# Sixteen half units of the dense node layer moved into the attention stage, a search by half pairs, and shorter last chunks

### What does this kernel compute?

```python
h = jnp.maximum(_layernorm(x, axis=-1), 0.0)
# layer 0: attention over the edges
h0 = h @ W
e = jax.nn.leaky_relu((h0 @ att_src)[src] + (h0 @ att_dst)[dst], NEG_SLOPE)
m = jax.ops.segment_max(e, dst, num_segments=N_NODES)
e = jnp.exp(e - m[dst])
denom = jax.ops.segment_sum(e, dst, num_segments=N_NODES)
alpha = e / (denom[dst] + EPS)
x = x + jnp.tanh(jax.ops.segment_sum(alpha[:, None] * h0[src], dst, num_segments=N_NODES) + bias)
# layer 1: messages and node update
n = jnp.maximum(_layernorm(x, axis=-1), 0.0)
msg_input = jnp.concatenate([n[src], n[dst], edge_attr], axis=1)
messages = _gelu(_gelu(msg_input @ W_m1 + b_m1) @ W_m2 + b_m2)
boxes = jax.ops.segment_sum(messages, dst, num_segments=N_NODES)
c = _gelu(jnp.concatenate([n, boxes], axis=1) @ W_c1 + b_c1)
x = x + (n + _gelu(c @ W_c2 + b_c2))
```

### Which lines change?

Of the 50 dense units, 8 are done as 16 half units (1,000 nodes each) in steps 0 to 15 of the attention stage, with buffers, semaphores and PSUM banks 4 to 6 of their own. The dense layer keeps 42 units, 21 trips; its 25 backward scans are spread over them. The search goes half a pair at a time through one PSUM bank, copies the counts out, and is interleaved with the other work. The last chunks hold 3, 1, 1, 1 pairs where they held 3, 2, 1, and the schedule has 28 steps. Some semaphores are merged, and an attention vector is broadcast when it is read.

```diff
-CHUNK_PAIRS = (5, 5, 5, 4, 3, 2, 1)
+CHUNK_PAIRS = (5, 5, 5, 4, 3, 1, 1, 1)
...
-             16: (10,), 17: (11,), 18: (12,), 19: (13,), 20: (14, 15), 21: (16,), 22: (17, 18), 23: (19,),
-             24: (20, 21), 25: (22,), 26: (23,), 27: (24,)}
...
+             16: (10,), 17: (11,), 18: (12,), 19: (13,), 20: (14, 15), 21: (16, 17), 22: (18,), 23: (19, 20),
+             24: (21, 22), 25: (23,), 26: (24,)}
...
-SEARCH_AT = {0: (0, 1), 1: (2, 3), 2: (4, 5), 3: (6, 7), 4: (8, 9), 5: (10, 11), 6: (12,), 7: (13,), 8: (14,),
-             9: (15,), 10: (16,), 11: (17,), 12: (18,), 13: (19,), 14: (20,), 15: (21,), 16: (22,), 17: (23,),
-             18: (24,)}
-STEPS = 29
+SEARCH_AT = {0: (0, 1), 1: (2, 3), 2: (4, 5), 3: (6, 7), 4: (8, 9), 6: (10,), 7: (11,), 8: (12,), 9: (13,),
+             11: (14,), 12: (15,), 13: (16,), 14: (17,), 16: (18, 19), 17: (20, 21), 18: (22, 23), 20: (24,)}
+STEPS = 28
+EARLY = 16
...
+    FIRST = EARLY * UA // UN
+    DENSE = UNITS - FIRST
+    TRIPS = DENSE // 2
...
+        def fills_of(i):
+            return range(PAIRS * i // TRIPS, PAIRS * (i + 1) // TRIPS)
...
+            def search(q, s):
+                half = 2 * q + s
+                dve.wait_ge(key_ps, half + 1)
+                if half >= 1:
+                    dve.wait_ge(found_ok, half)
+                ps = psum[3][0:P, 0:TE * P1].rearrange("p (j d) -> p j d", d=P1)
+                for j in range(TE):
+                    t = TP * q + TE * s + j
+                    dve.scalar_tensor_tensor(out=match[:, j, :], in0=ps[:, j, 0:P], scalar=src_key[:, t:t + 1],
+                                             in1=count_row[:, :], op0=ALU.is_equal, op1=ALU.mult).then_inc(match_ok, 1)
...
+                dve.tensor_copy(counts[:, e], ps[:, :, P]).then_inc(counts_ok, 1)
...
+            def sums_early(d):
...
+                dve.tensor_tensor(x1a[:, :, :], xa[:, :, :], bcast(tanh_bp, [P, TA, D], 1), ALU.add)\
+                    .then_inc(ax1_ok, 1)
...
+                dve.tensor_reduce(a_sum, x1a[:, :, :], AX.X, ALU.add).then_inc(astat_ok, 1)
...
+                dve.scalar_tensor_tensor(out=h1a[:, :, :], in0=bcast(a_sum, [P, TA, D], 2), scalar=-1.0 / D,
+                                         in1=x1a[:, :, :], op0=ALU.mult, op1=ALU.add).then_inc(acen_ok, 1)
...
+            def variance_early(d):
...
+                dve.tensor_reduce(vara[:, :], resa[:, :, :], AX.X, ALU.add).then_inc(avar_ok, 1)
...
+            def normalise_early(d):
...
+                dve.reciprocal(a_rstd, stda[:, :]).then_inc(astat_ok, 1)
...
+                dve.scalar_tensor_tensor(out=h1a[:, :, :], in0=h1a[:, :, :], scalar=0.0,
...
+                dve.tensor_tensor(s1a[:, :, :], x1a[:, :, :], h1a[:, :, :], ALU.add).then_inc(as1_ok, 1)
...
+            def finish_early(d):
...
+                dve.tensor_tensor(resa[:, :, :].rearrange("p j d -> p (j d)"), psum[5][0:P, :],
+                                  s1a[:, :, :].rearrange("p j d -> p (j d)"), ALU.add).then_inc(ares_ok, 1)
...
+            def keys(q, s, chunks_before):
+                half = 2 * q + s
                 pe.wait_ge(side_ok, 2 * (q + 1))
...
+                if half >= 1:
+                    pe.wait_ge(match_ok, TE * half)
+                    pe.wait_ge(counts_ok, half)
...
-            for i in range(PAIRS):
+            for i in range(TRIPS):
                 sums_nodes(i, 0)
...
-                fill_back(i)
+                for k in fills_of(i):
+                    fill_back(k)
```

More of the change, by code:

```diff
@@ L208, in gnn_two_layer_kernel @@
         last_t = two("last_t", [2 * D, UE])
+        xa = sb("xa", [P, TA, D])
+        x1a = sb("x1a", [P, TA, D])
+        h1a = sb("h1a", [P, TA, D])
+        s1a = sb("s1a", [P, TA, D])
+        resa = sb("resa", [P, TA, D])
+        h1at = sb("h1at", [2 * D, UE])
+        c1at = sb("c1at", [HC, 2, UE])
+        g2at = sb("g2at", [2 * D, UE])
+        vara = sb("vara", [P, TA])
+        stda = sb("stda", [P, TA])
         first_phase.close()
@@ L330, in gnn_two_layer_kernel @@
         a_done = sem("a_done")
+        counts_ok = sem("counts_ok")
+        d_xa = sem("d_xa")
+        ax1_ok = sem("ax1_ok")
+        acen_ok = sem("acen_ok")
+        asq_ok = sem("asq_ok")
+        avar_ok = sem("avar_ok")
+        astd_ok = sem("astd_ok")
+        astat_ok = sem("astat_ok")
+        ah1_ok = sem("ah1_ok")
+        as1_ok = sem("as1_ok")
+        aturn_ps = sem("aturn_ps")
+        aturn_ok = sem("aturn_ok")
+        ac1_ps = sem("ac1_ps")
+        ac1_ok = sem("ac1_ok")
+        az2_ps = sem("az2_ps")
+        ag2_ok = sem("ag2_ok")
+        aback_ps = sem("aback_ps")
+        ares_ok = sem("ares_ok")
+        d_ares = sem("d_ares")
         d_xn = sems("d_xn")
@@ L472, in store_decay, with nodes_early, load_early, store_early @@
                     .then_inc(d_decay_out, 16)
+            def nodes_early(dram, d):
+                return dram[d * UA:(d + 1) * UA, :].rearrange("(p j) d -> p j d", j=TA)
+            def load_early(d):
+                if d >= 1:
+                    sp.wait_ge(ax1_ok, d)
+                for a, b in ((0, PM), (PM, P)):
+                    sp.dma_start(xa[a:b, :, :], nodes_early(x, d)[a:b]).then_inc(d_xa, 16)
+            def store_early(d):
+                sp.wait_ge(ares_ok, d + 1)
+                for a, b in ((0, PM), (PM, P)):
+                    sp.dma_start(nodes_early(out, d)[a:b], resa[a:b, :, :]).then_inc(d_ares, 16)
+            load_early(0)
             searches = [q for k in range(STEPS) for q in SEARCH_AT.get(k, ())]
@@ L514, in _ @@
                 sp.wait_ge(d_last[s], 32 * ((PAIRS + 1 - s) // 2))
+            sp.wait_ge(d_ares, 32 * EARLY)
+            sp.sem_inc(a_done)
+            sp.wait_ge(a_done, 4)
+            for s in range(2):
                 load(s, s)
@@ L665, in last_turned, with square_early, root_early, turned_early @@
                     act.wait_ge(d_last[j % 2], 32 * (j // 2))
-                act.activation(last_t[j % 2][:, :], psum[6][:, 0:UE], ACT.Copy).then_inc(lastt_ok, 1)
+                act.activation(last_t[j % 2][:, :], psum[0][:, 0:UE], ACT.Copy).then_inc(lastt_ok, 1)
+            def square_early(d):
+                act.wait_ge(acen_ok, d + 1)
+                if d >= 1:
+                    act.wait_ge(avar_ok, d)
+                    act.wait_ge(d_ares, 32 * (d - 1))
+                act.activation(resa[:, :, :], h1a[:, :, :], ACT.Square, scale=D ** -0.5).then_inc(asq_ok, 1)
+            def root_early(d):
+                act.wait_ge(avar_ok, d + 1)
+                if d >= 1:
+                    act.wait_ge(astat_ok, 2 * d)
+                act.activation(stda[:, :], vara[:, :], ACT.Sqrt, bias=ln_eps[:, 0:1]).then_inc(astd_ok, 1)
+            def turned_early(d):
+                act.wait_ge(aturn_ps, d + 1)
+                if d >= 1:
+                    act.wait_ge(ac1_ps, 2 * d)
+                act.activation(h1at[:, :], psum[4][:, 0:UE], ACT.Copy).then_inc(aturn_ok, 1)
+            def gelu_hidden_early(d):
+                if d >= 1:
+                    act.wait_ge(az2_ps, d)
+                for q in range(2):
+                    act.wait_ge(ac1_ps, 2 * d + q + 1)
+                    act.activation(c1at[:, q, :], psum[5 + q][0:HC, 0:UE], ACT.Gelu, bias=bc1[:, 0:1])\
+                        .then_inc(ac1_ok, 1)
+            def gelu_out_early(d):
+                act.wait_ge(az2_ps, d + 1)
+                if d >= 1:
+                    act.wait_ge(aback_ps, d)
+                act.activation(g2at[:, :], psum[4][:, 0:UE], ACT.Gelu, bias=bc2[:, 0:1]).then_inc(ag2_ok, 1)
             for k in range(STEPS):
                 js, qs = ATTEND_AT.get(k, ()), SEARCH_AT.get(k, ())
+                if 1 <= k <= EARLY:
+                    gelu_out_early(k - 1)
+                if k < EARLY:
+                    square_early(k)
                 if k < PAIRS:
@@ L675, in _ @@
                     square_last(js[0] - 1)
+                if k < EARLY:
+                    root_early(k)
                 if k < PAIRS:
@@ L681, in _ @@
                     exps(chunk_at[k])
+                for q in qs[1:]:
+                    sides(q)
+                if k < EARLY:
+                    turned_early(k)
+                    gelu_hidden_early(k)
                 if js:
@@ L739, in _ @@
                 evacuate(2 * i)
-                more = i < PAIRS - 1
+                more = i < TRIPS - 1
                 gelu_hidden(2 * i, (0, 1, 2, 3))
@@ L966, in finish_edges @@
                 dve.tensor_tensor(logit[:, t], sc[:, :, 0], sc[:, :, 1], ALU.add).then_inc(logit_ok, 1)
[L968 to L980, removed]
+            def search(q, s):
[8 more added lines that the diff above has]
+                                             in1=count_row[:, :], op0=ALU.is_equal, op1=ALU.mult).then_inc(match_ok, 1)
+                e = slice(TE * s, TE * (s + 1))
+                if q >= 1:
+                    dve.wait_ge(place_ok, 3 * q - 2)
```

(135 more changed lines are left out.)

157 lines of the change are left out of this document (81 added, 76 removed).

### What did one profiled run look like?

One profiled execution on the slowest core, in us unless ns is written; L12 is line 12 of the kernel. 1 busy time (PEld: TensorE's weight loads), 2 busy tenths in 40 slices (PEclk: granted clock), 3 DMA queues, 4 the chain that ended last, 5 costly groups with the idle time before them and its releaser, 6 DMA issues.

```text
span 1610.6 us, 14332 instructions
## 1 busy us (share of the span) xinstructions
PE 956.4 (59%) x3843; PEld 540.5 (34%) x3843; DVE 1164.9 (72%) x1700; ACT 784.9 (49%) x1116; POOL 1067.2 (66%) x808
## 2 busy tenths in 40 slices
PE   1545435435353334433888888888888688888800
PEld 1544434435343224331333333333333222222200
DVE  5666677878877769866899999999999455555400
ACT  1122232323322223332666666766767588888700
POOL 7788888888888887008787878686000067877777
PEclk9766655565555555555788888888888799999955
DMA  3222233433333333326566666666553333333211
GB/s 82 58 68 67 65 65 70 93 70 80 72 67 63 71 72 70 65 51 140 125 150 150 155 154 159 156 158 155 140 141 103 92 79 83 84 82 80 55 18 18
DMA packets 138828, 150.04 MB, mean 93 GB/s; under 512 B 104275, under 2 KB 106407, under 8 KB 138750
## 3 DMA queue, kind: packets, MB, share of 16 engines
q1 hardware_dynamic: 100350, 123.36, 30.5%
q0 software_dynamic: 38400, 25.78, 8.9%
HBM read 90.93 MB, written 58.00 MB: 92 GB/s over the span
## 4 chain that ended last, share of the span: by engine, by line
POOL 44%; PE 20%; issue 17%; DVE 10%; ACT 6%; DMA 2%; SPq 0%; DVEq 0%; ACTq 0%; POOLq 0%
POOL out_dram L605 15%; POOL keep L584 15%; POOL keep L581 14%; PE psum_all L1457 7%; PE psum_all L1487 6%; ACT c1t L718 3%; PE psum_all L1476 3%; DVE h1n L1194 2%; DVE n_sum L1190 2%; DVE x1n L1187 2%; ACT n_sq L704 2%; PE psum_all L1467 2%; DMA decay<-decay_dram 1%; PE psum_all L1364 1%; DVE acc L1061 1%
## 5 line engine op out<-in xcount | busy, mean ns | idle before, releaser
L595 POOL DMA_INDIRECT keep<-table,table_i x200 | 311.6, 1558 | 174.0 <-issue 174.0
L605 POOL DMA_INDIRECT out_dram<-keep,last_idx x200 | 240.7, 1204 | 241.6 <-DVE keep L1311 169.7
L584 POOL DMA_INDIRECT keep<-in_x_dram,dst_i x200 | 260.6, 1303 | 61.0 <-issue 61.0
L581 POOL DMA_INDIRECT keep<-in_x_dram,src_i x200 | 253.2, 1266 | 63.6 <-issue 60.7
L1355 PE MATMUL psum_all<-ident,wh 125*65 125x125 f32 x200 | 53.4, 422 | 207.9 <-DVE wh L1048 123.7
L1457 PE MATMUL psum_all<-c1t,wc 96*64 96x500 f32 x400 | 163.1, 812 | 0.6 <-ACT c1t L718 0.6
L1376 PE MATMUL psum_all<-key_diff,side 100*125 100x126 f32 x400 | 116.3, 389 | 69.6 <-ACT side L635 53.4
L1487 PE MATMUL psum_all<-h1t,wc_bh 64*96 64x500 f32 x200 | 118.1, 672 | 60.0 <-ACT c1t L718 60.0
L718 ACT ACTIVATE c1t<-psum_all,bc 96x500 f32<-96x500 f32 x200 | 126.0, 667 | 42.7 <-PE psum_all L1487 40.6
L1303 DVE TENSOR_TENSOR_SCAN ends<-same,ends,psum_all 64x500 f32<-64x500 f32 x50 | 62.3, 1246 | 84.8 <-ACT psum_all L787 81.9
L1487 PE MATMUL psum_all<-h1t,wc_h 64*96 64x500 f32 x200 | 108.9, 625 | 21.9 <-ACT c1t L718 21.2
(11 more groups left out here) (173 smaller groups left out, 2314.3 us busy)
## 6 DMA issues: line engine op xcount, KB each, us to landing
xn<-in_x_dram SPq DMA_DIRECT2D x50, 480.0 KB
out_dram<-resn SPq DMA_DIRECT2D x50, 480.0 KB
src_b<-src_dram SPq DMA_DIRECT2D x25, 390.6 KB
decay<-decay_dram SPq DMA_DIRECT2D x25, 253.9 KB
last_dram<-last_t SPq DMA_DIRECT2D x50, 125.0 KB, 3.2
last_b<-last_dram SPq DMA_DIRECT2D x25, 250.0 KB, 5.6
same_b<-same_dram SPq DMA_DIRECT2D x25, 250.0 KB, 6.7
fill_dram<-fill SPq DMA_DIRECT2D x25, 250.0 KB, 4.1
```

What stands on the lines that cost most here:

```text
L581: pool.indirect_dma_start(out=keep[:, t, 0, :], out_offset=None, in_=x, in_offset=bass.IndirectOffsetOnAxis(ap=src_i[:, t:t + 1], axis=0)) ...
L584: pool.indirect_dma_start(out=keep[:, t, 1, :], out_offset=None, in_=x, in_offset=bass.IndirectOffsetOnAxis(ap=dst_i[:, t:t + 1], axis=0)) ...
L595: pool.indirect_dma_start(out=keep[:, t, 0, :], out_offset=None, in_=table, in_offset=bass.IndirectOffsetOnAxis(ap=table_i[:, t:t + 1], ax ...
L605: pool.indirect_dma_start(out=out, out_offset=bass.IndirectOffsetOnAxis(ap=last_idx[:, t:t + 1], axis=0), in_=keep[:, t, 0, :], in_offset= ...
```

### How fast was the old version?

| | before |
|---|---|
| median of 3 runs | 1613.74 us (1609.32 to 1615.44) |
| the profiled execution: time, span | 1612.46 us, 1610.6 us |
| attention stage, from the chain: until the first load of dense nodes | 730.93 us |
| dense node layer: last piece of its matmuls in the chain begins | 1259.35 us |
| VectorE busy | 1164.9 us (72%) |
| GpSimd busy | 1067.2 us (66%) |
| TensorE matmul busy | 956.4 us (59%) |
| ScalarE busy | 784.9 us (49%) |
| TensorE clock granted, 40:664 / 794:1294 us | 0.50 to 0.70 / 0.83 of full speed |

### What did the forecast say?

VectorE was to overtake GpSimd's gathers as the attention stage's limit. Dense layer -73, later last pair +12, one step fewer -15, slower gathers +10 gave -66 us; with a few us for new waits, 1551 us, 8 in 10 for 1525 to 1582.

### Did it help?

Change in run time: +3.7%.

The changed kernel takes 1670.91 us (median of 4 runs, 1669.08 to 1675.81) beside 1613.73 us (4 runs) for the kernel before: ratio 1.0369, interval 1.0353 to 1.0385. The profiled execution has a span of 1667.3 us, 56.7 us more than before.

What follows compares the result with a forecast made beforehand.

Steps and rivals of the forecast that it cites:

- the slack that the prediction counted on: Attention stage until about 640 us: VectorE waits 47.4 us for GpSimd's gathers over the last 16 or so steps.
- the search's waits for TensorE would shrink by half or more: Attention stage: VectorE's 23.5 us of search waits should at least halve where other work now stands between the halves.
- Four dense trips fewer, less four scans that remain: Dense layer: four trips of 20.5 us go, 82 us; four scans stay, 9 us; 73 us given back.
- The moved work costs 81 us of VectorE's time: Attention stage: half units bring VectorE 5.0 us per step, 81 us in all.
- some 10 us for the split search: Attention stage: the split search adds some 10 us of copies and smaller reductions to VectorE's work.
- VectorE takes the last pair up 10 to 15 us later: Attention stage: VectorE overtakes the gathers as limit, so the last gathered pair is taken up 10 to 15 us later.
- One attention step fewer at the end: End of the attention stage, after the gathers: one step fewer is left, saving 15 us.
- Gathers might slow down beside a busier VectorE: Attention stage: it ends perhaps 10 us later if gathers slow down beside a busier VectorE.
- The strongest way to a slower kernel: Attention stage: half units' four-engine chain stalls VectorE, 16 steps growing 5.0 plus 3 us, 128 us; about 1654 us; slower: 0.03.

### Why the prediction failed

The main cause, shown by the runs: the change moved the search's comparisons to the head of the step in TensorE's and VectorE's lists, but left the ScalarE operation that makes their operand (`side`, 2.1 us) behind the square of this step's edges, which VectorE itself has only just centred. Every searching step then runs VectorE, ScalarE, TensorE, VectorE one after the other. VectorE's wait for the comparisons in the attention stage rose from 71.1 to 175.6 us. With nothing changed but that operation's place, ahead in ScalarE's list for every searched pair, the same kernel took 1547.2 us instead of 1670.9; the kernel before took 1609.4 beside it.

The waits also took away the slack that the prediction counted on for the half units. With the half units left out and the operation still late, the kernel took 1673.1 us: the attention stage ended 63.5 us later than before (794.39 against 730.93 us), and VectorE waited only 5.0 us for gathered rows. The half units then added 64.4 us to the stage (858.82). With the operation ahead and no half units, VectorE waited 79.6 us for gathered rows, and there the half units added only 20.1 us to the stage (737.37 against 717.30).

- The step that failed: the prediction said that the search's waits for TensorE would shrink by half or more, because other work now stands between the halves. It looked at where VectorE reads, and not at where ScalarE produces. Work between the halves helps the second half (no wait at all in a step with one search, read in order of time); the first half lost the work that had stood ahead of it and waited 6.27 us in that step. The forecast was read from 23.5 us of such waits between 222 and 640 us, steps 8 to 23; in these steps of the changed kernel they are 82.3 us, for 13 searched pairs instead of 11. With the operation ahead they are 19.6 us there and 54.4 us in the whole stage, which is still not the halving that was forecast.
- Four dense trips fewer, less four scans that remain, give back 73 us: right, 71.2 us measured.
- The moved work costs 81 us of VectorE's time, and some 10 us for the split search: right in size, 87 us more busy between the first and the last pair.
- VectorE takes the last pair up 10 to 15 us later: wrong, 143 us (786.2 against 643.1). With the operation moved ahead it is 22 us (665.2): VectorE is busy 86 us more than before (547.7 against 461.7), and its wait for gathered rows fell from 62.5 to 6.0 us, which takes in most of that. The term was also low by its own figures: 81 and 10 us of work, less 47.4 us of waits for the gathers and half of the 23.5 us, leave some 32 us, and 17 with the 15.1 us of waits for the gathers before 222 us, which the prediction did not name.
- One attention step fewer at the end, 15 us: right, 88 us became 73.
- Gathers might slow down beside a busier VectorE, 10 us: they did not. The gathers of source and of destination rows take 1233 and 1297 ns on average, 1266 and 1303 before; GpSimd lost its time waiting for VectorE, 74.4 us.
- The strongest way to a slower kernel was put at 128 us in the attention stage, for a chain of the half units through four engines. The stage grew by 127.9 us, but that agreement is by chance: 63.5 us of it came without any half units, from the search. Its idea that the half units' work would not be absorbed came true for the other 64.4 us, 4.0 us on average in each of 16 steps, but not for the reason given: it was the search's chain through VectorE, ScalarE and TensorE that stalled VectorE.

What the change holds apart from the misplaced operation is close to the sum that was forecast: the run with it moved ahead, 1547.2 us, has the shorter dense layer, the shorter end of the attention stage (72 us) and about 20 us of cost for the half units, by which the last pair is taken up later (665.2 us, and 645.1 without them).

### What carries over to other kernels?

When a reader moves forward in one engine's list, follow its operand back through every engine that makes it: each producer must move forward as well, or the reader waits for work of its own step. If a run of waits has the same length in each step, read one step in order of time and see which engine started late, and behind what. A stalled operation at the head of an ordered list also holds back the ready ones behind it, so moving only the last reader hands the wait to its neighbour: with VectorE's first read of the search moved up to 4.7 us of work later and ScalarE's list left as it was, the kernel took 1654.8 us, only 16 us less. And work that is to fill another engine's slack costs its full price once a new wait has used that slack up.

### What did the runs show of the hardware?

The granted TensorE clock differed between kernels with nearly the same work, which was not expected. These windows are of the changed kernel with the operation ahead in ScalarE's list and without the half units (start and end, length, then busy us and instructions of TensorE, its weight loads, VectorE, ScalarE and GpSimd, then granted TensorE clock, DMA share, GB/s):

```profile
40.00:140.00 100.00, 59.85 (x258) 55.42 (x259) 65.43 (x178) 24.45 (x26) 80.49 (x65) 1.00 0.27 66
140.00:240.00 100.00, 39.17 (x173) 35.17 (x172) 61.91 (x136) 21.26 (x26) 80.80 (x64) 1.00 0.24 55
...
440.00:540.00 100.00, 71.04 (x310) 64.23 (x309) 91.62 (x213) 37.36 (x46) 80.50 (x65) 1.00 0.37 86
540.00:640.00 100.00, 45.31 (x196) 38.36 (x197) 90.56 (x172) 35.01 (x49) 75.84 (x60) 0.52 0.36 75
```

It had the full clock, 2.4 GHz, until 540 us and then nearly the half, 1.2 GHz; the kernel before was at 0.50 to 0.70 in all of its 26 us windows from 40 to 664 us, and the same kernel with the half units at 0.54 from 34 to 665 us. What decides it stays open. The time did not follow it: four executions of the kernel without half units had mean clocks of 0.705 to 0.842 and took 1595.0 to 1597.8 us, the shortest at 0.705. So the clock does not explain the 50 us or so by which the half units shorten this kernel (1596.1 us without them, 1547.2 with).
